# A mixture-of-experts stage with its second product transposed: weights stationary, tokens streamed, result turned back on TensorE

**Profiler page.** How to read it: one execution, slowest core, us unless ns; L and a number is a source line. 1 busy time by engine, 2 the same in 40 slices (tenths; PEclk the granted TensorE clock), 3 DMA queues, 4 the chain that set the end, 5 groups by cost and what they waited for, 6 DMA issues and landing times.

```text
span 1388.2 us, 13366 instructions
## 1 busy us (share of the span) xinstructions
PE 1191.0 (86%) x3826; PEld 603.2 (43%) x3826; DVE 1015.8 (73%) x1381; ACT 736.1 (53%) x3172; POOL 112.7 (8%) x217
## 2 busy tenths in 40 slices
PE   0111674799989999999999999999999999999997
PEld 0000231244334444444444444555555555555555
DVE  3776578778978898898897936766677667576744
ACT  6888777788777696685576602222222222222223
POOL 1000000000000000000000001111111111111111
PEclk9956787999989999999999999999999999999999
DMA  9999998999999999887877967655555365555200
GB/s 348 374 400 395 369 356 348 370 370 363 373 339 347 359 355 351 293 341 284 326 281 281 356 279 266 257 198 197 197 197 197 137 258 197 197 197 198 76 16 16
DMA packets 32297, 383.75 MB, mean 276 GB/s; under 512 B 6152, under 2 KB 6368, under 8 KB 9696
## 3 DMA queue, kind: packets, MB, share of 16 engines
q1 hardware_dynamic: 25344, 369.11, 69.8%
q0 software_dynamic: 6528, 13.69, 3.3%
q10 hardware_dynamic: 352, 0.10, 0.0%
HBM read 378.69 MB, written 4.19 MB: 276 GB/s over the span
## 4 chain that ended last, share of the span: by engine, by line
PE 70%; DMA 13%; DVE 11%; ACT 4%; issue 1%; POOL 0%; DVEq 0%; SPq 0%; ACTq 0%
PE bank L605 50%; DMA raw<-in_adj 12%; PE bank L667 8%; PE bank L683 8%; DVE turned L468 4%; ACT discard L365 4%; DVE part L493 3%; DMA turned<-in_L_ffn_W 2%; DVE g L468 1%; PE bank L633 1%; DVE prod L468 1%; PE bank L647 1%; DVE xs L453 1%; PE bank L641 1%; PE bank L692 0%
## 5 line engine op out<-in xcount | busy, mean ns | idle before, releaser
L605 PE MATMUL bank<-turned,g 128*128 128x512 f32 x1644 | 743.4, 600 | 29.8 <-DVE turned L468 29.1
L365 ACT ACTIVATE discard<-raw 128x256 bf16<-128x256 f32 x1408 | 563.0, 402 | 66.4 <-DMA raw<-in_adj 65.7
L468 DVE STREAM_TRANSPOSE turned<-raw 128x1024 f32<-128x1024 f32 x411 | 479.1, 1213 | 11.7 <-DMA raw<-in_adj 6.9
L605 PEld LDWEIGHTS bank<-turned,g 128*128 128x128 f32 x1644 | 308.5, 192 | 391.8 <-issue 342.4
L365 ACT ACTIVATION_READ_ACCUMULATOR discard<-raw 128x1 f32 x1408 | 264.9, 188 | 0.0
L493 DVE TENSOR_REDUCE part<-raw 128x5 f32<-128x1280 f32 x128 | 187.0, 1466 | 92.0 <-DMA raw<-in_adj 91.9
L556 DVE SCALAR_TENSOR_TENSOR turned<-turned 128x512 f32<-128x512 f32 x128 | 96.0, 751 | 130.2 <-ACT turned L418 129.5
L683 PEld LDWEIGHTS bank<-turned 128*128 128x128 f32 x1024 | 129.1, 192 | 38.3 <-issue 38.0
L418 ACT ACTIVATE turned<-bank,b_t 128x512 f32<-128x512 f32 x128 | 87.9, 687 | 108.9 <-PE bank L667 108.9
L683 PE MATMUL bank<-turned 128*128 128x128 f32 x1024 | 131.7, 277 | 0.0
L303 POOL DMA_DIRECT2D xs<-in_x x128 | 70.3, 556 | 717.6 <-DVE g L475 713.4
(11 more groups left out here) (73 smaller groups left out, 446.8 us busy)
## 6 DMA issues: line engine op xcount, KB each, us to landing
raw<-in_adj SPq DMA_DIRECT2D x176, 2048.0 KB, 8.5
xs<-in_x POOLq DMA_DIRECT2D x128, 64.0 KB, 5.4
out<-turned POOLq DMA_DIRECT2D x64, 64.0 KB, 6.3
turned<-in_L_ffn_W POOLq DMA_DIRECT2D x2, 512.0 KB, 17.9
w_sb<-in_L_gnn_W ACTq DMA_DIRECT2D x1, 64.0 KB
turned<-in_L_ffn_b POOLq DMA_DIRECT2D x3, 16.0 KB, 6.9
rw_nat<-in_L_ffn_router_w ACTq DMA_DIRECT2D x1, 16.0 KB
b_nat<-in_L_ffn_b ACTq DMA_DIRECT2D x1, 4.0 KB
```

Source lines behind the costliest of these rows:

```text
L365: nc.scalar.activation(discard[:, k % 2, :], raw[:, n % RAW, i, :], ACT.Copy, accum_out=part[:, s % 2, i, 2 * q + h:2 * q + h + 1])\
L468: nc.vector.transpose(dst, src[:, :, :, p[1] % TQ, :]).then_inc(piece_turned, 1)
L605: ins = nc.tensor.matmul(bank[:, :], g[:, t, HB * h + b, :], slot(p)[:, b, :], start=(b == 0 and p in opens), stop=(b == HB - 1 and p in c ...
```

**Timings so far.**

- time, median of 3 runs (lowest to highest): 1385.42 us (1385.14 to 1387.22)
- the profiled execution: 1390.01 us, span 1388.2 us
- TensorE busy: 1191.0 us (86%), 3826 instructions
- DVE busy: 1015.8 us (73%)
- ACT busy: 736.1 us (53%)
- line 683, `output`: 1024 matmuls of 128 columns
- line 667, `hidden`: 256 matmuls of 512 columns
- busy tenths of TensorE in 40 slices: 0111674799989999999999999999999999999997
- the same of ACT: 6888777788777696685576602222222222222223

**Reference program.**

```python
def gnn(H, A, W):
    d = jnp.sum(A, axis=1) ** (-0.5)
    return relu((d[:, None] * A * d[None, :]) @ H @ W)

def ffn(xf):
    idx = jnp.argmax(xf @ router_w.T + router_b, axis=-1)
    h = relu(einsum('nd,ndh->nh', xf, W1[idx]) + b1[idx])
    return relu(einsum('nh,nhd->nd', h, W2[idx]) + b2[idx])

x = x + gnn(layernorm(x), adj, W)
x = x + ffn(layernorm(x))
```

**Change tried.** The second product of `experts` swaps its operands. Before, 128 tokens of `hid` were stationary and the 128 columns of the weights were streamed, four times for a slice, and the result had tokens on partitions. Now the weights of the slice are stationary and all 512 tokens are streamed, so the result in `po` has features on partitions; the bias product is swapped in the same way. `emit` then has three parts in place of one: ACT copies `po` out with the relu to `o_t`, which shares the memory of `y`, TensorE turns its four 128 x 128 blocks back into `po`, and DVE adds them to `x1`.

```diff
@@ -185,6 +185,7 @@
         x1 = spare(3, 0, 2 * B * D).rearrange("p (k b d) -> p k b d", k=2, b=B)
         y_t = [y_t1[:, :], spare(4, 0, B * P)]
         y = spare(6, 0, B * D).rearrange("p (b d) -> p b d", b=B)
+        o_t = y.rearrange("p b d -> p (b d)")
         hot_t = [spare(5, k * B * P // 2, B * P // 2).bitcast(BF16)[0:3 * E, :] for k in range(2)]
         logit, hit = (spare(4, B * P + k * B * E, B * E).rearrange("p (b e) -> p b e", b=B) for k in range(2))
         b2_sb, b2_rest = (spare(6, B * D + k * D, D)[0:3 * E, :] for k in range(2))
@@ -249,6 +250,8 @@
         f_relu = sem("f_relu")
         f_hid = sem("f_hid")
         f_o_part = sem("f_o_part")
+        f_o_kept = sem("f_o_kept")
+        f_o_turned = sem("f_o_turned")
         f_res = sem("f_res")
         stored = [sem(f"stored{i}") for i in range(2)]
 
@@ -418,6 +421,10 @@
                     nc.scalar.activation(hid[k % 3], pz[(c + 1) % 2][:, :], ACT.Relu, bias=b1_t[:, c:c + 1])\
                         .then_inc(f_relu, 1)
 
+            def emit(n):
+                act.wait_ge(f_o_part, SLICES * (n + 1))
+                nc.scalar.activation(o_t, po[:, :], ACT.Relu).then_inc(f_o_kept, 1)
+
             for i in range(TAIL):
                 for what, *n in steps_at.get(i, []):
                     if what == "message":
@@ -428,6 +435,8 @@
                         choose(*n)
                     elif what == "experts":
                         experts(*n)
+                    elif what == "emit":
+                        emit(*n)
 
         @block.vector
         def _(dve):
@@ -557,9 +566,9 @@
                                                    ALU.is_equal, ALU.mult).then_inc(f_hid, 1)
 
             def emit(n):
-                dve.wait_ge(f_o_part, SLICES * (n + 1))
-                nc.vector.scalar_tensor_tensor(x1[:, n % 2, :, :], po[:, :].rearrange("p (b f) -> p b f", b=B), 0.0,
-                                               x1[:, n % 2, :, :], ALU.max, ALU.add).then_inc(f_res, 1)
+                dve.wait_ge(f_o_turned, n + 1)
+                nc.vector.tensor_tensor(x1[:, n % 2, :, :], po[:, :].rearrange("p (b f) -> p b f", b=B),
+                                        x1[:, n % 2, :, :], ALU.add).then_inc(f_res, 1)
 
             todo = list(range(len(chunks1), len(chunks)))
             for i in range(TAIL):
@@ -675,15 +684,10 @@
                             pe.wait_ge(b2_split, 1)
                         else:
                             pe.wait_ge(f_res, n)
-                        for b in range(B):
-                            nc.tensor.matmul(po[:, b * D:b * D + D], hot_t[n % 2][:, b * P:b * P + P], b2_sum[:, :],
-                                             start=(b == 0), stop=False, skip_group_check=True)
+                        nc.tensor.matmul(po[:, :], b2_sum[:, :], hot_t[n % 2], start=True, stop=False)
                     pe.wait_ge(f_hid, k + 1)
-                    for b in range(B):
-                        ins = nc.tensor.matmul(po[:, b * D:b * D + D], hid[k % 3][:, b * P:b * P + P], w2_sb[:, c, :],
-                                               start=False, stop=(c == SLICES - 1 and b == B - 1),
-                                               skip_group_check=True)
-                    ins.then_inc(f_o_part, 1)
+                    nc.tensor.matmul(po[:, :], w2_sb[:, c, :], hid[k % 3], start=False, stop=(c == SLICES - 1))\
+                        .then_inc(f_o_part, 1)
 
                 if quarter == 0:
                     if n == 0:
@@ -698,6 +702,12 @@
                 if quarter == QUARTERS - 1:
                     output(SLICES - 2)
                     output(SLICES - 1)
+
+            def emit(n):
+                pe.wait_ge(f_o_kept, n + 1)
+                for b in range(B):
+                    ins = nc.tensor.transpose(po[:, b * D:b * D + D], o_t[:, b * P:b * P + P], ident[:, :])
+                ins.then_inc(f_o_turned, 1)
 
             for i in range(TAIL):
                 if i < len(phase2):
```

**Effect.** About level: a run takes 0.40% more time than it did.

| | before | after |
|---|---|---|
| time, median (lowest to highest) | 1385.51 us (1384.82 to 1387.22), 6 runs | 1390.48 us (1388.89 to 1394.14), 6 runs |
| ratio to before, 95% interval | | 1.0040 (1.0025 to 1.0055) |
| the profiled execution | 1390.01 us, span 1388.2 | 1389.66 us, span 1387.9 |
| from the second message to the end of the last DVE operation | 510.13 us | 514.67 us |

What follows compares the result with a forecast made beforehand. TensorE was taken to bound the kernel through phase 2. Outputs -5.6, transposes +6.9 and the last two tiles +1.15 and +1.4 summed to +3.9 us, or 1389.3 us, 8 times in 10 between 1387.2 and 1391.8.

Steps and rivals of the forecast that it cites:

- the swap saves only a little: Second product on TensorE: eight slices save at most 0.38 us a tile, taken as 0.35; 16 tiles give -5.6 us.
- The price of the transposes: TensorE, end of a tile: four added transposes take 0.49 us, in 14 tiles with pieces around them +6.9 us.
- ACT's copy and DVE's longer wait are hidden in the steady tiles: Steady tiles: ACT's copy runs under a piece of about 1.7 us; DVE's next work waits for the message anyway.
- the round trips stand open in the last two tiles: End of the kernel, nothing covers copy and transposes: +1.15 us for the tile before the last, +1.4 for the last.
- The strongest way to the other side: Second product: narrow matmuls cost more elsewhere, swap saves 0.06 us a slice, 7.7 in all; about 1387.2 us; within 0.2%: 0.25.

**Why the forecast of 1389.3 us was right.**

The forecast was slower by 3.9 us, with a range of 1387.2 to 1391.8; measured were 1390.48 us, 5.0 us slower.

**The main cause.** Bringing the swapped result back (ACT's copy and four transposes a tile) costs more than the swap gives. With the swap alone (DVE adds the unturned result) the kernel took 1383.4 us beside 1387.2 for the kernel before, 3.9 us less by the ratio of the runs; with the turning alone (the products in their old form) it took 1396.1, 7.2 us more by the ratio and 8.9 by the medians. In the traces, from the second tile's first product (`message`) on, the two are -4.0 and +8.0 us, and the change has +4.5. Of the 8.0, 5.6 lie in thirteen steady tiles, each longer by the 0.43 to 0.44 us that the transposes hold TensorE, and 2.4 are the waits that stand open at the end.

**That the swap saves only a little** was right in kind and too large in size. The forecast took the last three of a tile's eight outputs (one output is one slice's share of the second product), 24 matmuls of 128 columns in 2.72 us, as the price of all eight, and put the saving at 0.35 us a tile. In the steady tiles TensorE was held about 7.24 us a tile by the outputs before and 7.00 after: 0.24 us. Nearly all of the difference is one wait. The last of the eight outputs now waits for its input, which leaves DVE at 1319.61: its weight load starts at 1319.66, and the three outputs take 2.70 us in place of 2.58. Faster outputs ran into the unchanged chain of hidden product, ACT and DVE. A small rest is that most outputs that alternate with a hidden product held TensorE for 0.89 us before (1319.00 to 1319.89), not 0.907. The miss is 0.11 us in 16 tiles, 1.8 us. The row of before that starts the 0.89 us:

```profile
1319.00 1.05 PE L683 MATMUL bank<-turned 128*128 128x128 f32 x8
```

Few weight loads were exposed to begin with: the change took away 64.5 us of TensorE's loading time (603.2 before, 538.7 after), and the outputs hold it only 3.8 us less.

**The price of the transposes** was put at 0.49 us a tile, from four transposes of the same size that the kernel before has in its `flip` step. They hold TensorE 0.43 to 0.44 (1252.32 to 1252.75), which is 0.8 us less over 14 tiles. It is luck that this took back part of the first miss. A single one is listed with 273 ns, but four in a row hold the engine about 0.11 us each. The Trainium skill ("TensorE: Matmul & The Clock Gate", section "Part 4: PE-mode transpose") gives about 275 ns for a 128 x 128 transpose of bf16 in one kernel; these are float32, and the trace agrees for the duration, 273 ns, while the hold in a row is less than half of it.

**That ACT's copy and DVE's longer wait are hidden in the steady tiles** was right. ACT copies from 1320.83 to 1321.43 while TensorE works on a piece until the transposes at 1322.34, and DVE, which adds from 1322.98 to 1323.67, has its next work, which follows from the next tile's `message`, only at 1325.12. With the turning alone the tile period grew by 0.43 us, the transposes' own hold and nothing more.

**That the round trips stand open in the last two tiles** was right: forecast were +1.15 and +1.4 us, measured +1.08 and +1.32. With only these two tiles put back to the old form, the stretch from the last `message` to the end returned to 33.22 us, from 35.26, where the kernel before has 33.23; the kernel took 1389.4 us, 1.8 more than before by the ratio (-0.1 to +3.6).

**The ledger.** 14 x 0.44 = +6.2 us for transposes, 16 x 0.24 = -3.8 for outputs, +1.1 and +1.3 at the end: +4.8 us, beside +5.0 in the medians. The traces from the second `message` on hold the transposes of 13 tiles and the outputs of 15: 5.7 - 3.6 + 2.4 = +4.5 us, and +4.5 is measured.

**The strongest way to the other side**, that narrow matmuls cost more elsewhere than in the row read, needed a swap that saves 0.06 us a slice. It saved 0.03. The Trainium skill ("TensorE: Matmul & The Clock Gate", section "Back-to-back issue gap") would have spoken for that side by its sustained figures, 81 ns for a matmul of 128 columns and 131 ns for one of 512: as an estimate by them four narrow ones cost 324 ns against 131, and the swap would more than halve the outputs. Here four narrow float32 products take 0.907 us and a wide one 0.86, a ratio of 1.05. The same section's isolated formula, N / 2.4 + 2.5 ns, gives by estimate four times 55.8 against 215.8, a ratio of 1.03. The trace comes near that ratio, though not near the times themselves: its float32 instructions take about twice as long, 113 and 430 ns.

**What to carry to other kernels.**

On a TensorE that is never idle, as in the steady tiles here, a swap of the stationary and the streamed operand that keeps the number of streamed columns may move little: here 0.24 of 7.24 us a tile, with a quarter of the instructions. Count columns first, then instructions, and then every transpose that brings the result back. Take the price of an instruction from its start to the next one's start, in the same neighbourhood, and ask whether a faster consumer now catches up with its producer. The last tiles, with nothing left to run beneath them, pay every new handover in full; look at them on their own, since a step that is free in the middle costs over 1 us there.

**What the runs showed of the hardware.**

- One late load cost TensorE more than the wait. In the profiled execution of before, TensorE sat idle for 3.43 us until the expert weights came, and then the granted clock was 0.69 of full speed on average over the next 4.1 us (the two levels are 1.2 and 2.4 GHz); six matmuls took 4.18 us. After the change the idle time at the same place was 1.06 us, the clock stayed at 1.00, and the six took 3.03. The first tile was 3.7 us longer for it, and the trace of before reached its second `message` 4.9 us later in all, which hides the 4.5 us that the change costs from there on. So the two profiled executions came to the same span, while the medians differ by 5.0 us; the other 1.2 us lie ahead of the first tile and were not followed. The windows view of before, with the columns stretch, length, busy time of PE, PEld, DVE, ACT and POOL, PEclk, DMA share and GB/s:

```profile
850.00:854.00 4.00, 0.76 (x3) 0.09 (x1) 1.47 (x2) 0.60 (x1) 0.00 (x0) 1.00 1.02 340
854.00:858.10 4.10, 3.91 (x6) 1.45 (x7) 1.43 (x2) 1.37 (x2) 0.00 (x0) 0.69 0.99 422
```

- That wait differs from run to run: 3.4, 1.1, 1.9, 1.3 and 1.8 us in the five traces. Whether it also makes the spread of the executions that were timed without a profile (7.7 us among the 23 of before) stays open.
